# Two PSUM banks for the attention values, two for the filler work, and the filler's pieces placed and paced anew

## The edit

- PSUM has eight banks. Before, four were `sc`, one `av`, three `fb`. Now four are `sc`, two `av`, two `fb`; units alternate between the two `av` banks, so the first `pv` of a unit waits for the division of the unit before the last one.
- Pieces that fill a bank with a matmul group take the two `fb` banks in turn (`big`). The small users (the transposes, `h_group`) take the bank that the next group will use, do not advance the ring, and are set into the middle of a group.
- Steps at which a piece was issued are noted (`done_at`), and a piece can be held until so many steps after that (`past`, `held`). `load_u` is issued two tiles ahead in place of one.
- The gate arithmetic is cut in two (`gate_a`, `gate_b`) and rewritten for one exponential call per tile in place of two.
- The layer norms of the second sequence's first four tiles start earlier, and their transposes go into groups.
- The passes per step in the second half are reckoned at each step from what is left, with a cap of 6.

The diff, cut to its core (the `done_at` calls in `load_u`, `tr_u`, `z_group`, `ln3`, `tr3`, `exps` and `tr_h`, the folding of the layer norm's last step into `ln_apply`, and the bodies of the gate are left out):

```diff
-        av = ctx.enter_context(nc.psum_tensor("av", [128, 512], F32))
-        fb = [ctx.enter_context(nc.psum_tensor("fb%d" % i, [128, 512], F32)) for i in range(3)]
+        av = [ctx.enter_context(nc.psum_tensor("av%d" % i, [128, 512], F32)) for i in range(2)]
+        fb = [ctx.enter_context(nc.psum_tensor("fb%d" % i, [128, 512], F32)) for i in range(2)]
...
-        def next_bank():
+        def next_bank(big=False):
+
+
+            if len(ring["list"]) == 2 and not big:
+                return ring["list"][ring["n"] % 2]
             b = ring["list"][ring["n"] % len(ring["list"])]
             ring["n"] += 1
             return b
...
+        mark = {}
+
+        def done_at(name):
+            mark[name] = clock["m"]
+
+        def past(name, dm):
+
+            return lambda: state["tail"] or name in mark and clock["m"] >= mark[name] + dm
+
+        def held(group, ready):
+            return [(group[0][0], group[0][1], ready)] + group[1:]
+
...
             out = []
             for sl in range(4):
                 out += k_group(0, sl, sl, j) if j > 1 else []
-                out += q_group(0, sl, sl, j)
+                if j == 2:
+                    out += within(q_group(0, sl, sl, j), first[sl])
+                    if sl < 2:
+                        out.append((0.0, lambda sl=sl: in1_ln(sl + 2), None))
+                else:
+                    out += q_group(0, sl, sl, j)
                 out += v0_group(sl, j)
             return out
 
         fdone = {}
         ones = []
-        for t in range(3):
-            ones.append([(0.0, lambda t=t: pre_x(1, t), None)])
-        for tt in range(4):
-            ones.append([(1.0, lambda tt=tt: in1_ln(tt), None)])
-            if tt:
-                ones.append([(2.0, lambda tt=tt: tr_in(ln_of[1, tt - 1], 4, tt - 1), None)])
-        ones.append([(2.0, lambda: None, None)])
-        ones.append([(2.0, lambda: tr_in(ln_of[1, 3], 4, 3), None)])
+        first = [(2.0, lambda tt=tt: tr_in(ln_of[1, tt], 4, tt), None) for tt in range(4)]
+
+        def within(group, item, at=4):
+            return group[:at] + [item] + group[at:]
+
         for sl in range(4):
             f = 4 + sl % 2
             qs = [q_group(1, sl, f, mo) for mo in range(NCH)]
...
             if sl < 3:
                 for tt in range(3, -1, -1):
                     t = (sl + 1) * 4 + tt
-                    qs.insert(6 + 5 * tt, [(2.0, lambda t=t, tt=tt, f=f: tr_in(ln_of[1, t], 9 - f, tt), None)])
-                    qs.insert(2 + 5 * tt, [(0.0, lambda t=t: in1_ln(t), None)])
+                    i = len(qs) * (2 * tt + 2) // 9
+                    qs[i] = within(qs[i], (2.0, lambda t=t, tt=tt, f=f: tr_in(ln_of[1, t], 9 - f, tt), None))
+                    i = len(qs) * (2 * tt + 1) // 9 - 1
+                    qs.insert(i, [(0.0, lambda t=t: in1_ln(t), None)])
             ones += qs
             ones.append([(0.0, lambda f=f: xfm_free.__setitem__(f, pe_done()), None)])
 
         need = {}
+        for t in range(3):
+            add(lambda t=t: pre_x(1, t))
         filler += head_pair(1)
         need[1] = len(filler)
         for n, wT, dst in (("k", wkT_sb, wkl_sb), ("v", wvT_sb, wvl_sb)):
             for i in range(NCH):
                 filler += fold_group(n, wT, dst, i, 1)
+                if n == "v" and i in (2, 5):
+                    add(lambda i=i: in1_ln(i // 3))
             add(lambda n=n: fold_bias(n, 1), 1.0)
         add(fold_end)
...
                 later(2, exps)
                 return ev
             return late_group(NA, lambda k: x3fm[s][:, k, :], lambda k: astk[:, k, :], NCH, evict,
-                              lambda: [x3_tok[n], w_tok["astk"]], parts=2)
...
         add(ffn_begin)
+        add(lambda: load_u(0), 0.0, lambda: u_ready(0))
+        add(lambda: load_u(1), 0.0, lambda: u_ready(1))
         filler += bo_quanta()
-        add(lambda: load_u(0), 0.0, lambda: u_ready(0))
-        add(lambda: tr_u(0), 2.0)
-        def gated(n):
-            add(lambda: gate_mul(n), 0.0, lambda: n in hm_tok)
-
-        for n in range(NT - 2):
-            if n + 1 < NT - 2:
+        add(lambda: tr_u(0), 2.0, past(("l", 0), 2))
+
+        def late(n):
+            return n == NT - 4
+
+        at_late = []
+        for n in range(NT):
+            cur = n < NT - 2
+            tu = [(2.0, lambda n=n: tr_u(n + 1), past(("l", n + 1), 2))] if n + 1 < NT - 2 else []
+            if cur:
+                z0 = held(z_group(n, 0), past(("u", n), 1))
+                filler += z0[:4] + ([] if late(n + 1) else tu) + z0[4:6]
+            if n > 1:
+                add(lambda n=n: gate_a(n - 2), 0.0, past(("e", n - 2), 1))
+            if cur:
+                filler += z0[6:]
+            if n + 2 < NT - 3:
+                if not late(n + 2):
+                    add(lambda n=n: load_u(n + 2), 0.0, lambda n=n: u_ready(n + 2))
+            elif late(n + 1):
+                at_late.append(len(filler))
                 add(lambda n=n: load_u(n + 1), 0.0, lambda n=n: u_ready(n + 1))
-            filler += z_group(n, 0)
-            if n > 0:
-                add(lambda n=n: tr3(n - 1), 2.0)
-            filler += z_group(n, 1)
+                add(lambda n=n: load_u(n + 2), 0.0, lambda n=n: u_ready(n + 2))
+            t3 = [(2.0, lambda n=n: tr3(n - 1), past(("x", n - 1), 3))] if 0 < n < NT - 1 else []
+            if cur:
+                z1 = z_group(n, 1)
+                filler += z1[:4] + t3 + z1[4:6]
+            else:
+                filler += t3
             if n > 1:
-                add(lambda n=n: tr_h(n - 2), 0.25)
-            if n > 0:
-                filler += h_group(n - 1)
-            if n + 1 < NT - 2:
-                add(lambda n=n: tr_u(n + 1), 2.0)
+                add(lambda n=n: gate_b(n - 2), 0.0, past(("ga", n - 2), 1))
+            if cur:
+                filler += z1[6:]
+            h = held(h_group(n - 1), past(("t", n - 1), 1)) if 0 < n < NT - 1 else []
             if n > 1:
-                filler += y_group(n - 2, 0)
-            if n == 0:
-                add(lambda: None, 8.0)
-            add(lambda n=n: ln3(n))
-            if n > 1:
-                filler += y_group(n - 2, 1)
-            if n > 0:
-                gated(n - 1)
-        e, f = NT - 4, NT - 3
-        add(lambda: tr_h(e), 0.25)
-        filler += y_group(e, 0)
-        add(lambda: tr3(f), 2.0)
-        filler += y_group(e, 1)
-        filler += h_group(f)
-        gated(f)
-        add(lambda: tr_h(f), 0.25)
-        filler += y_group(f, 0) + y_group(f, 1)
+                y0, y1 = y_group(n - 2, 0), y_group(n - 2, 1)
+                filler += y0[:2] + [(0.25, lambda n=n: tr_h(n - 2), past(("gb", n - 2), 1))] + y0[2:6] + h
+                filler += y0[6:8] + held(y0[8:], past(("h", n - 2), 1)) + y1[:4] + (tu if late(n + 1) else [])
+            else:
+                filler += h
+                y1 = []
+            filler += y1[4:6]
+            if cur:
+                add(lambda n=n: ln3(n), 0.0, past(("z", n), 3))
+            filler += y1[6:]
+        n_tail = len(filler)
...
-            av_tok[g] = P.op("T", mm, exp_tok[g], vw, mul_tok.get(u - 1) if s == 0 else None,
-                             bfree[4] if g == 0 else None)
+            av_tok[g] = P.op("T", mm, exp_tok[g], vw, mul_tok.get(u - 2) if s == 0 else None,
+                             bfree[4 + u] if u < 2 and s == 0 else None)
             if s == 7:
...
                 if tq % 2 == 1 and tq // 2 + 2 < 4:
                     later(2, lambda: load_q(tq // 2 + 2))
 
-        ring["list"], ring["n"] = [5, 6, 7], 0
+        ring["list"], ring["n"] = [6, 7], 0
         rate0 = total0 / (NM // 2 - 8.0)
-        rate1 = (total1 - 238.0) / (NM // 2 - 32.0)
-        rate2 = (238.0 - 80.0) / 31.0
         credit = 0.0
         n_all = len(filler)
+        part1 = sum(c for c, _, _ in filler[n_in:at_late[0]])
+        part2 = sum(c for c, _, _ in filler[at_late[0]:n_tail])
+        queued = {"n": 0.0}
+
+        def rate_of(m):
+
+            if m < NM // 2:
+                return rate0
+            left = part1 - queued["n"]
+            if m < NM - 31:
+                return min(max(left, 0.0) / (NM - 31.0 - m), 6.0)
+            return min(max(left + part2, 0.0) / max(NM - 10.0 - m, 1.0), 6.0)
 
         def pop():
             cost, fn, _ = filler.pop(0)
             fn()
+            if n_all - len(filler) > n_in:
+                queued["n"] += cost
             return cost
 
         def tick():
...
                 credit -= pop()
             qk(2 * m)
             qk(2 * m + 1)
-            rate = rate0 if m < NM // 2 else rate1 if m < NM - 32 else rate2
+            rate = rate_of(m)
             credit = min(credit + rate, 1.6 * rate)
             while filler and credit > 0 and (filler[0][2] is None or filler[0][2]()):
                 credit -= pop()
...
         state["tail"] = True
         for i in range(4):
             bfree[i] = exp_tok[NSTEP - 1]
```

(106 more changed lines are left out.)

4 lines of the change are left out of this document (removed).

## The program it belongs to

```python
def attn(x):
    q = heads(x @ Wq + bq)
    k = heads((x @ Wk + bk) @ Wl + bl)
    v = heads((x @ Wv + bv) @ Wl + bl)
    p = softmax(q @ k.T / 8)                      # per head, 2048 x 2048
    return merge(p @ v) @ Wo + bo

def ffn(x):
    base = x @ base_W.T + base_b
    shared = (x @ shared_A.T) @ shared_B.T        # rank 16
    gate = softmax(x @ router_W.T + router_b)     # 6 experts
    w = top2(gate) / (sum(top2(gate)) + 1e-6)
    routed = sum_e w[e] * ((x @ routed_A[e].T) @ routed_B[e].T)
    return base + shared + routed

x = x + layernorm(attn(layernorm(x)))
x = x + layernorm(ffn(layernorm(x)))
```

## The kernel as it stood

| what | value |
| --- | --- |
| time, median of 3 runs | 1544.07 us (1543.49 to 1546.52) |
| profiled execution, its time | 1545.22 us |
| its span (slowest core; all cores) | 1543.7 us (1526.3 to 1543.7) |
| TensorE (PE) busy | 1352.1 us, 88% |
| ScalarE (ACT) busy | 1053.8 us, 68% |
| VectorE (DVE) busy | 663.4 us, 43% |
| GpSimd (POOL) busy | 417.1 us, 27% |
| exponential of one half step, 1024 x128 | 1025 ns, x1024 |
| VectorE's move of a `y_group` bank out of PSUM | 691 ns, x62 |
| VectorE's copy of a transpose or of values out of PSUM (three shapes) | 644 ns, x53 |
| TensorE idle ahead of `tr_u` (L709), from 780 to 1480 us, all releasers | 39.8 us |

### One profiled run, no edit

The page is one execution under the profiler, slowest core; times in us unless marked ns, Lnnn a source line. Parts: engine busy times, 40 slices in busy tenths (PEclk is TensorE's granted clock), DMA queues, the critical chain, the costliest instruction groups (busy, mean ns, idle before and its releaser), DMA issues.

```text
span 1543.7 us, 43311 instructions; the slowest of 8 cores (1526.3 to 1543.7 us)
## 1 busy us (share of the span) xinstructions
PE 1352.1 (88%) x17136; PEld 829.8 (54%) x17136; DVE 663.4 (43%) x1603; ACT 1053.8 (68%) x1197; POOL 417.1 (27%) x573
## 2 busy tenths in 40 slices
PE   2699995999999999999968989998898798888873
PEld 1347563566656665655535555555555455555431
DVE  3422233333232323232225556555565455554555
ACT  2426773777777777777746778777787587688631
POOL 4200002101010101010014555555555444552521
PEclk9899997999999999999979999999999899999986
DMA  9910003202020211024622222212212211211110
GB/s 197 212 29 6 9 8 99 69 16 67 17 63 16 60 26 50 22 73 88 106 80 65 70 83 70 83 64 84 70 60 87 70 63 56 84 50 59 40 69 28
DMA packets 68422, 99.06 MB, mean 64 GB/s; under 512 B 29584, under 2 KB 47120, under 8 KB 67712
## 3 DMA queue, kind: packets, MB, share of 16 engines
q1 hardware_dynamic: 56224, 82.18, 16.8%
q0 software_dynamic: 11712, 13.06, 6.0%
q10 hardware_dynamic: 288, 1.05, 0.2%
HBM read 76.40 MB, written 32.93 MB: 71 GB/s over the span
## 4 chain that ended last, share of the span: by engine, by line
PE 73%; DVE 9%; issue 5%; DMA 5%; ACT 4%; POOL 3%; DVEq 0%; SPq 0%; POOLq 0%; ACTq 0%
PE fb L363 34%; PE sc L991 16%; PE av L1021 14%; PE fb L415 4%; ACT p_sb L1008 3%; DMA xst<-x 3%; DMA urow<-u_scr 2%; PE fb L709 1%; PE sc L363 1%; DVE y_sb L869 1%; DVE sta L246 1%; DVE sty L246 1%; DVE x L743 1%; PE fb L787 1%; PE av L363 1%
## 5 line engine op out<-in xcount | busy, mean ns | idle before, releaser
L1008 ACT ACTIVATE p_sb<-sc 128x1024 bf16<-128x1024 f32 x1024 | 991.8, 1025 | 361.6 <-PE sc L993 355.6
L1021 PEld LDWEIGHTS av<-v_sb,p_sb 128*128 128x128 bf16 x8192 | 324.2, 98 | 128.8 <-issue 41.1
L1021 PE MATMUL av<-v_sb,p_sb 128*128 128x65 bf16 x8192 | 345.4, 195 | 19.9 <-DVE u_sb L1049 18.7
L991 PE MATMUL sc<-q_sb,k_sb 64*128 64x256 bf16 x2048 | 334.5, 275 | 16.4 <-ACT p_sb L1008 14.2
L993 PE MATMUL sc<-q_sb,k_sb 64*128 64x256 bf16 x2048 | 336.7, 276 | 0.0
L991 PEld LDWEIGHTS sc<-q_sb,k_sb 64*128 64x128 bf16 x2048 | 145.2, 95 | 86.2 <-issue 47.4
L993 PEld LDWEIGHTS sc<-q_sb,k_sb 64*128 64x128 bf16 x2048 | 141.5, 95 | 0.0
L363 PE MATMUL fb<-bw_sb,x3fm 128*128 128x512 bf16 x496 | 139.6, 398 | 0.1
L254 POOL TENSOR_SCALAR rsa<-sta 128x1 f32<-128x1 f32 x32 | 7.2, 226 | 482.1 <-DVE sta L250 387.6
L363 PE MATMUL fb<-wo_sb,ut 128*128 128x512 bf16 x496 | 134.5, 389 | 2.7 <-DVE ut L240 2.7
L363 PE MATMUL fb<-xfm,wq_sb 128*128 128x512 bf16 x496 | 126.9, 385 | 0.9 <-DVE xfm L240 0.9
(11 more groups left out here) (175 smaller groups left out, 1439.0 us busy)
## 6 DMA issues: line engine op xcount, KB each, us to landing
xst<-x SPq DMA_DIRECT2D x64, 512.0 KB, 5.1
out<-y_sb SPq DMA_DIRECT2D x32, 512.0 KB, 3.0
urow<-u_scr SPq DMA_DIRECT2D x30, 256.0 KB, 3.8
u_scr<-u SPq DMA_DIRECT2D x64, 64.0 KB, 1.9
q_scr<-kq SPq DMA_DIRECT2D x32, 128.0 KB, 2.3
q_sb<-q_scr SPq DMA_DIRECT2D x4, 1024.0 KB, 7.2
u_scr<-u_sb SPq DMA_DIRECT2D x8, 512.0 KB, 3.5
wl_sb<-wl POOLq DMA_DIRECT2D x2, 1024.0 KB, 43.7
```

The lines of the kernel that those rows point to most:

```text
L991: t.matmul(sc[slot][:, ci * 256:(ci + 1) * 256], k_sb[0:64, j, c * 128:(c + 1) * 128], qa[0:64], start=True, stop=True, tile_position=(0, 0))
L1008: exp_tok[g] = P.op("S", lambda a: a.activation(ps[:], sc[slot][:], AF.Exp, bias=-SHIFT, scale=1.0), tok, av_tok.get(g - 4))
L1021: r = t.matmul(av[:, o:o + 65], ps[:, h * 512 + ci * 256 + qh * 128:h * 512 + ci * 256 + (qh + 1) * 128], v_sb[:, j, c * 130 + h * 65:c * ...
```

## Measured

Change in run time: -5.3%.

The changed kernel takes 1462.97 us (median of 4 runs, 1461.15 to 1467.92) against 1545.3 us for the kernel before beside it: a ratio of 0.9473, with a 95% interval of 0.9447 to 0.95.

The account below looks back on a forecast made before the run. TensorE was taken to bound both halves, with 95 us idle in the second. 1544 us less 89 us of ended waits, plus 29 us for bank changes and 4 us for held pieces, gave 1488 us, range 1464 to 1528.

Parts of the forecast that it names:

- The sum of waits that go: TensorE's waits for u, the second value bank, held pieces and the second sequence's earlier norms: together 89 us would end.
- what comes in their place: Added time in the attention steps: 29 us for filler bank changes and 4 us for steps where held pieces stop the filler.
- The tail kept its chain: In the tail after the attention steps, the chain was forecast to stay; no gain or loss was counted.
- 1544 - 89 + 29 + 4: Whole kernel: old time less ended waits, plus bank changes and held-piece steps, giving 1488 us.
- The reading of the transposes of u: Ahead of the transposes of u: all 39.8 us taken as the late load, including waits put down to small VectorE steps.
- The term of the second value bank: Before a unit's first product: a second value bank would end TensorE's 18.7 us of waits.
- The holds: Holding pieces would end waits of 10.9 us at the first layer-norm transpose and 5.0 us at the gated one.
- The price of two filler banks: Groups wait for banks to be moved out: 30 tiles, eight changes each, 0.12 us on average, 29 us.
- The way in which it could have ended slower: VectorE's queue, stopped behind GpSimd's norms, moves banks out late: 120 us lost, 1575 us; chance of slower 0.10.

## Afterwards

### Why the prediction was right in its direction and too cautious in size

The forecast was 1488 us, in a range from 1464 to 1528 us; 1463.0 us was measured. The main cause of the gain is that TensorE no longer stands behind inputs that come late at the head of its in-order queue, and of these the load of u was the largest: put two tiles ahead by itself in the kernel before, it took 37.0 us off (1544.0 to 1507.0 us). Undone one by one in the changed kernel, the earlier layer norms of the second sequence's first tiles were worth 20.2 us, the holds (pieces kept back some steps until their input is there) 21.0 us and the second value bank 5.8 us. The four make 84.0 us, against 82.3 us measured; being taken from different kernels they need not add up exactly. Over the attention steps TensorE's idle time fell by 60.9 us (114.5 to 53.6 us) and its busy time by 26.5 us (1253.0 to 1226.5 us).

- The sum of waits that go, 89 us, and of what comes in their place, 33 us, was nearly right: it said that 56 us of idle time would go, and the trace has 60.9 us less. By the rows that name them, 85.5 us of the waits went and 24.6 us came, 20.7 us at transposes and 3.9 us ahead of the query-key product. The tail kept its chain (52.5 and 53.2 us).
- The step that failed is the sum's silence on the clock: 1544 - 89 + 29 + 4 took the waits at their own length, as if TensorE's busy time stayed. The same matmuls also took 26.5 us less busy time (1253.0 to 1226.5 us on one core, both traces without missing records in the steps), while the granted clock over the steps rose from 0.97 to 1.00. That is the size of the miss: 1488 less 26.5 is 1461.5 us, and 1463.0 us was measured. The rest is small: 4.9 us more idle time went than was forecast, and prologue and tail are 2.7 us longer on that core. That the waits bring the low clock is shown by the load of u moved alone: in the eighth of the steps that gained most, the clock rose from 0.96 to 0.99 and the busy time fell from 152.2 to 144.0 us, for 1% fewer matmuls. In the rows of the kernel before a wait and the low clock stand together:

```profile
1200.50:1204.50 4.00, 0.42 (x8) 0.25 (x5) 1.69 (x10) 1.71 (x2) 2.43 (x5) 0.90 0.79 252
1204.50:1210.00 5.50, 5.30 (x38) 3.08 (x39) 0.69 (x1) 2.34 (x6) 2.19 (x1) 0.50 0.01 3
```

```profile
1123.68 1.25 PE L363 MATMUL fb<-bw_sb,x3fm 128*128 128x512 bf16 x5
...
1207.91 2.31 PE L363 MATMUL fb<-bw_sb,x3fm 128*128 128x512 bf16 x5
```

  Those two windows (stretch, length, busy time by engine with TensorE first, clock) hold the 3.78 us for the load of u and what came after it: the granted clock is 0.50, the level of 1.2 GHz, and five passes take 2.31 us in place of the 1.25 us of an earlier stretch at 1.00. The Trainium skill gives in "TensorE: Matmul & The Clock Gate", Part 1, 1.2 GHz and 2.4 GHz as the two states of the clock gate; the trace agrees, with 0.50 and 1.00 in these two stretches.
- The reading of the transposes of u, that rows which named small VectorE steps were the same late load, was right: with only that load moved, the waits that had been 39.8 us left 1.8 us in the longest row.
- The term of the second value bank was too large. It was set at its old waits, 18.7 us, and taking the bank away again cost 5.8 us: with one bank the new order has only 10.3 us of these waits.
- The holds were set at 10.9 and 5.0 us of waits and are worth 21.0 us: without them the idle time is 11.7 us and the busy time 10.0 us more, and the clock falls to 0.96 and 0.95 in the eighths with the first and the last tiles.
- The price of two filler banks was set at 29 us. The trace shows 20.7 us of such waits at transposes, and they are a matter of who shares a bank: with one value bank and a third filler bank that only the small users (the transposes and the router and low-rank product) take, they were gone and the kernel took 1453.2 us. With the same three banks in plain rotation it took 1498.5 us.
- The way in which it could have ended slower, VectorE's queue stopped behind GpSimd, is in the trace but small: 120 us were feared, and all the transposes' waits for a bank are 20.7 us. Here it is in one tile of the changed kernel (start, length, instruction):

```profile
1031.83 2.34 POOL L764 TENSOR_TENSOR y_sb<-y_sb,x 128x1024 f32<-128x1024 f32 x1
1031.87 2.33 DVE L856 CAST gt<-gi 128x2 f32<-128x2 uint32 x1
1034.11 0.68 DVE L774 TENSOR_TENSOR x<-fb,bo_t 128x512 f32<-128x512 f32 x1
...
1034.93 0.61 PE L813 MATMUL fb<-identb,xn 128*128 128x128 bf16 x8 [1.57 <-DVE x L774]
```

  A copy of two numbers per row takes 2.33 us beside GpSimd's addition, the bank's move starts behind it, and the transposes wait 1.57 us for that bank.

### What to carry to other kernels

Where one engine bounds the time and works its queue in order, count the waits at the head of that queue and then look at the clock right behind them: here the 60.9 us of idle time that went brought 26.5 us of busy time along. A load that stands in a DMA queue behind a store which waits for an engine is as late as that engine, so issue it a whole tile ahead, and do not trust the name of the releaser when the wait has several. When PSUM banks are shared, follow the bank of each user through one whole tile: the same three banks gave 1498.5 us in plain rotation and 1453.2 us with one set aside for the small users.

### What the runs showed of the hardware that was not expected

Small VectorE instructions stretched to the end of a GpSimd instruction beside them. The copy of two indices per row, from 850 to 1300 us, in the kernel before and in the changed one (busy, mean ns, idle before):

```profile
L808 DVE CAST gt<-gi 128x2 f32<-128x2 uint32 x21 | 7.0, 334 | 2.2
```

```profile
L856 DVE CAST gt<-gi 128x2 f32<-128x2 uint32 x21 | 26.8, 1275 | 0.0
```

Its mean went from 334 to 1275 ns, though it is the same copy; the new order sets it beside GpSimd's last steps for a tile, and in the tile shown above it takes as long as the addition, 2.33 us beside 2.34 us. Of the 21 copies in that stretch of the changed kernel, 15 took 0.75 to 2.34 us, and each of these began after a GpSimd scaling or addition over 128x1024 numbers and ended 0.02 to 0.03 us after it; the other six took 0.15 to 0.16 us. VectorE's busy time rose from 663.4 to 709.5 us. The Trainium skill, "SBUF — State Buffer", section "Who interferes with whom", says that VectorE's copies and casts can contend with GpSimd for a shared pair of ports, in the modes that use two ports, and that of the two that meet the one that issues first keeps the pair and "the other **fully blocks** (not throttle)"; the trace agrees, in that each slow copy began later and its end follows that of GpSimd's instruction.
